# Attention front reordered and seven narrow routed tiles written out, in a fused attention and mixture-of-experts block

## The chip, the cores and the metric

The kernel runs on one core of one Trainium2 chip. The metric is the device time of one execution, in microseconds (us), lower is better. Five engines work side by side and meet through semaphores: TensorE (PE), VectorE (DVE), ScalarE (ACT), GpSimd (POOL) and SyncE (SP, which issues most DMAs).

## The reference

T = 2048 tokens (B = 4 sequences of L = 512), width D = 256. Two residual steps, each behind a layer norm and scaled with the tanh of a scalar gate:

```
# 1. autocorrelation attention: per sequence, over all 8 heads
corr = irfft(rfft(q) * conj(rfft(k)))          # q from norm(x), k and v from ctx
mean_value = corr.mean(heads, channels)         # [B, L]
_, index = top_k(mean_value.mean(axis=0), 6)    # six lags
tmp_corr = softmax(mean_value[:, index])
agg = sum_i roll(v, index[i]) * tmp_corr[:, i]
x = x + tanh(g_xattn) * (agg @ Wo.T + bo)
# 2. mixture of experts: 2 shared and 8 routed experts, hidden 1024, top 2
h = norm(x)
shared = sum_n gelu(h @ Wfc_sh[n].T) @ Wproj_sh[n].T
top_idx = top_k(sigmoid(h @ centroids.T + routing_bias), 2)
routed = sum_e combine[e] * (gelu(h @ Wfc_r[e].T) @ Wproj_r[e].T)
x = x + tanh(g_ffn) * (h + shared + routed)
```

## The kernel before, in words

The order of work on each engine is written out by hand; a counter (semaphore) stands between any two engines that depend on each other. An engine does its list strictly in order.

**Front** (attention). The correlation is computed by matrix products with folded halves. `Wk`, `Wq` are multiplied once (L507) into `wkq`; DVE converts it (L1032) and copies two bias vectors (L512, L515, L1034). Then, for each sequence b: `zjob` (L538) multiplies the context with `wkq`; `xntjob` (L552) transposes the normalised rows; from b = 1 on `bandjob(b-1)` (L567) multiplies both. ACT and DVE empty each PSUM bank in two halves (`zhalf`/`zevac`, `xnthalf`/`xntevac`, `bandhalf`/`bandevac`). The rows are normalised by DVE for b = 0 (`norm_first`, L1096); for b = 1 to 3 DVE takes the statistics (`norm`), and POOL does a Newton iteration of 12 small operations and one operation for each of the four row tiles (`normalised`, L430). Behind the first context product PE has `outproducts` (L523, L527: value and output weights, `wvo` and `ubias`), which DVE empties.

Each band goes to DRAM and comes back skewed (L346, L349, both on SP). `ps[0:36, 0]` sums the skewed bands (L602); after the fourth, ACT and DVE find lags and softmax (L899 to L1181), and a row goes to DRAM and back (L354, L358). PE meanwhile runs eight `ujob`s (L581, context times `wvo`), two of them ahead of the sum and six behind. `uevac` folds their results on DVE. `circulant(b)` (L1193 to L1195) prepares four matrices, and `mixjob(b)` (L621 to L630) mixes; `mixed` adds to the rows, and a second norm and `xtpair` (L646) give the operand of the experts.

**Conversions.** The expert weights come as 80 pieces of 256 KB, eight for an expert. For each, ACT writes a float16 high part (`high(p)`, L877) and DVE the rest (`low(p)`, L1110). Of these, FRONT = 24 are done in the front: four behind each band (b = 0, 1, 2), four behind the fourth, eight ahead of `circulant`. SP issues pieces between the bands' stores. The rest follows in the units of the first pass, by the list `PIECES`.

**First pass.** UNITS_A = 48 units m. In a unit PE does `up(m+3)` (L685) and `down(m)` (L705); ACT a gelu and a float16 copy (L927, L930); DVE the low part (`split`, L1236). A bank is added to the rows by DVE at the units in LAST (7, 15, 31, 47; `add_block`, L1376). Between them stand the routing steps: `logits`, `totals` (L665) and `places` (L669 to L671) on PE, and some sixty small DVE operations in units 10 to 21. POOL then scatters token numbers (L477) and gathers the rows of the routed tiles (L489); `turn` (L720) transposes them.

**Routed pass.** 23 tiles: 16 wide ones (256 rows) and seven narrow ones (128 rows), four groups each, with `rup` (L766) for the next tile beside `rdown` (L783). `routed_tiles` lays out this list for every engine: a hardware loop over pairs of tiles, its rest in straight line, and the same again for the narrow ones. The expert's number is read into a register (`expert`).

**Last pass.** UNITS_C = 16 units of the second shared expert. POOL gathers 32 result tiles (L497) into eight buffers, DVE adds them (`combine`, L1376) by the list `COMBINES`, and SP stores four output blocks of 512 KB (L378), the last behind everything.

## Time and profile before

| | us |
|---|---|
| median of 3 runs | 543.16 (542.12 to 544.4) |
| the profiled execution, its own time | 541.76 |
| its span, first to last instruction | 540.0 |
| PE busy | 490.7 (91%) |
| DVE busy | 268.6 (50%) |
| ACT busy | 262.4 (49%) |
| POOL busy | 164.0 (30%) |
| mean granted TensorE clock | 0.966 |

The span is shorter than the execution's own time by 1.76 us, which lie around it. Busy shares are means over stages with different limits.

### The profile page before, as it was taken

Reading aid. Unit: us, or ns where it says so; the run is one execution under the profiler, and the core shown is the slowest. Engines: PE = TensorE matmul, PEld = TensorE weight load, DVE = VectorE, ACT = ScalarE, POOL = GpSimd, SP = SyncE. Lnnn points to the kernel's source line nnn. Section 1 sums busy time; section 2 is a strip of 40 time slices with the busy share of each in tenths; the row PEclk is TensorE's granted clock in tenths of the full one; section 3 lists DMA queues with packets and bytes.
Section 4 is the critical chain, followed back from the end, with each engine's and each line's share of the span. In section 5 each row is a group of like instructions: output and inputs, shape, how many; then the busy total and the mean of one; then the engine's idle time right before and its main releaser. Section 6 shows DMA issues by size and latency. Waiting matters only on the chain.

```text
span 540.0 us, 10922 instructions
## 1 busy us (share of the span) xinstructions
PE 490.7 (91%) x3700; PEld 373.6 (69%) x3701; DVE 268.6 (50%) x598; ACT 262.4 (49%) x514; POOL 164.0 (30%) x256
## 2 busy tenths in 40 slices
PE   5988786799998999998999999999999998899892
PEld 5466373355765666666888898888888977776562
DVE  1876659756655897756333233322233222223754
ACT  0367233323742688874555555555455444445430
POOL 2484000157700277743111121111200101005772
PEclk9989997799998999999999999999999998999987
DMA  7916634111410077463011111111111121002444
GB/s 233 323 43 202 217 98 163 39 40 39 121 56 2 22 213 236 119 195 100 12 50 50 47 39 58 39 58 39 49 40 50 31 51 26 24 30 79 127 138 126
DMA packets 31787, 48.93 MB, mean 91 GB/s; under 512 B 5892, under 2 KB 16164, under 8 KB 31752
## 3 DMA queue, kind: packets, MB, share of 16 engines
q1 hardware_dynamic: 25016, 36.85, 21.3%
q0 software_dynamic: 5072, 11.47, 7.7%
q8 instruction: 22, 0.36, 0.3%
q10 hardware_dynamic: 1664, 0.15, 0.2%
q14 instruction: 13, 0.11, 0.1%
HBM read 37.79 MB, written 10.66 MB: 90 GB/s over the span
## 4 chain that ended last, share of the span: by engine, by line
PE 77%; DVE 9%; POOL 5%; DMA 3%; ACT 3%; issue 3%; SPq 0%; DVEq 0%; ACTq 0%; POOLq 0%
PE ps L766 20%; PE ps L783 19%; PE ps L685 15%; PE ps L705 12%; POOL wr L430 3%; PE ps L581 2%; DVE xres L1376 2%; PE ps L720 2%; DMA band_d<-wr 1%; DVE xres L1207 1%; PE ps L628 1%; ACT hs L930 1%; DVE wr L1110 1%; DVE stats L1040 1%; ACT ps L927 1%
## 5 line engine op out<-in xcount | busy, mean ns | idle before, releaser
L1236 DVE SCALAR_TENSOR_TENSOR hs<-ps,hs 128x512 f16<-128x512 f32 (+1 forms) x156 | 100.2, 642 | 220.7 <-ACT hs L930 220.6
L927 ACT ACTIVATE ps<-ps 128x512 f32<-128x512 f32 (+1 forms) x156 | 84.8, 544 | 125.8 <-PE ps L685 72.8
L766 PE MATMUL ps<-rt,wr 128*128 128x256 f16 (+1 forms) x1104 | 123.0, 259 | 7.1 <-DVE hs L1236 3.9
L930 ACT ACTIVATE hs<-ps 128x512 f16<-128x512 f32 (+1 forms) x156 | 87.1, 559 | 63.9 <-PE ps L783 61.8
L783 PE MATMUL ps<-wr,hs 128*128 x936 | 117.4, 274 | 0.1
L766 PEld LDWEIGHTS ps<-rt,wr 128*128 x1104 | 98.5, 98 | 22.7 <-issue 11.1
L783 PEld LDWEIGHTS ps<-wr,hs 128*128 128x128 f16 x936 | 89.5, 98 | 11.7 <-issue 0.2
L489 POOL DMA_INDIRECT rt<-yn_d,gidx x39 | 37.6, 963 | 185.6 <-PE ps L720 177.9
L685 PE MATMUL ps<-xt,wr 128*128 128x512 f16 x192 | 49.3, 398 | 1.8 <-DVE xt L1230 1.8
L477 POOL DMA_INDIRECT tok_d<-tok,place x32 | 36.2, 1130 | 48.0 <-DVE place L1333 38.6
L705 PE MATMUL ps<-ws,hs 128*128 128x256 f16 x384 | 47.2, 275 | 2.3 <-DVE xres L1376 2.3
L705 PE MATMUL ps<-wr,hs 128*128 128x256 f16 x384 | 48.5, 277 | 0.3 <-DVE xres L1376 0.3
L685 PE MATMUL ps<-xt,ws 128*128 128x512 f16 x192 | 47.2, 385 | 0.0
L705 PEld LDWEIGHTS ps<-wr,hs 128*128 128x128 f16 x384 | 37.8, 99 | 13.0 <-issue 1.5
L705 PEld LDWEIGHTS ps<-ws,hs 128*128 128x128 f16 x384 | 37.7, 99 | 12.8 <-issue 3.0
L497 POOL DMA_INDIRECT rt<-yslot_d,slots x32 | 31.4, 980 | 42.3 <-DMA yslot_d<-stage 29.2
L685 PEld LDWEIGHTS ps<-xt,wr 128*128 128x128 f16 x192 | 19.3, 102 | 20.7 <-issue 3.6
L685 PEld LDWEIGHTS ps<-xt,ws 128*128 128x128 f16 x192 | 19.1, 99 | 17.2 <-issue 1.1
L1110 DVE SCALAR_TENSOR_TENSOR wr<-stage,wr 128x512 f16<-128x512 f32 x44 | 29.1, 686 | 3.1 <-ACT wr L877 3.0
L877 ACT ACTIVATE wr<-stage 128x512 f16<-128x512 f32 x44 | 26.0, 623 | 0.8 <-DVE wr L1110 0.8
L433 POOL DMA_DIRECT2D yn_d<-wr x4 | 3.3, 828 | 53.1 <-ACT wr L914 52.2
L538 PE MATMUL ps<-wr 128*128 128x512 f32 x32 | 17.4, 695 | 0.0
(225 smaller groups left out, 457.8 us busy)
## 6 DMA issues: line engine op xcount, KB each, us to landing
stage<-in_W SPq DMA_DIRECT2D x48, 256.0 KB, 3.2
wr<-in_W SPq DMA_DIRECT2D x20, 256.0 KB, 3.3
yslot_d<-stage SPq DMA_DIRECT2D x16, 256.0 KB, 2.1
xt<-in_W SPq DMA_DIRECT2D x12, 256.0 KB, 3.5
wr<-in_ctxT SPq DMA_DIRECT2D x4, 512.0 KB, 10.1
xres<-in_x SPq DMA_DIRECT2D x4, 512.0 KB, 10.1
yn_d<-wr POOLq DMA_DIRECT2D x4, 512.0 KB, 3.6
out_y<-xres SPq DMA_DIRECT2D x4, 512.0 KB, 3.4
```

The source lines that it names most:

```text
L477: pool.indirect_dma_start(tok_d, bass.IndirectOffsetOnAxis(place[:, n, k:k + 1], 0), tok[:, n:n + 1], None).then_inc(s.tok_out, 16)
L489: pool.indirect_dma_start(xs[:, j % RR, h, :], None, yn_d, bass.IndirectOffsetOnAxis(gidx[:, a:a + 1], 0)).then_inc(xsin[j % RR], 16)
L497: pool.indirect_dma_start(gat[:, c % 8], None, yslot_d, bass.IndirectOffsetOnAxis(slots[:, tile_of(c), c % 2:c % 2 + 1], 0)).then_inc(gin[ ...
L685: last = mm(ps[:, m % RH, :], wtile(w, a, k, f * P, P), xt[:, c, k, b * L:(b + 1) * L], start=(j == 0), stop=(j == 5))
L705: last = mm(out, hs[:, m % RH, a, t * P:(t + 1) * P], vtile(w, c, f), start=(opens and j == 0 and t % 2 == 0), stop=(m in LAST and j == 2) ...
L766: last = mm(ps[:, n % RH, f * cols:(f + 1) * cols], wtile(w, a, k, (FU * g + f) * P, P), xst[:, j % RR, c, k, 0:cols], start=(m == 0), sto ...
L783: last = mm(ps[:, YBANK + j % RR, h * D:(h + 1) * D], hs[:, n % RH, a, f * cols + h * P:f * cols + (h + 1) * P], vtile(w, c, FU * g + f), ...
L877: act.activation(weights_of(p)[:, 0, :], stage_of(p), ACT.Copy, scale=SC).then_inc(s.piece_high, 1)
L927: act.activation(ps[:, n % RH, 0:cols], ps[:, n % RH, 0:cols], ACT.Gelu, scale=1.0 / (SC * SC)).then_inc(s.g_ready, 1)
L930: act.activation(hs[:, n % RH, 0, 0:cols], ps[:, n % RH, 0:cols], ACT.Copy, scale=SC).then_inc(s.hi_done, 1)
L1110: v.scalar_tensor_tensor(out=w[:, 1, :], in0=stage_of(p), scalar=SC, in1=w[:, 0, :], op0=ALU.mult, op1=ALU.subtract).then_inc(s.piece_low, 1)
L1236: v.scalar_tensor_tensor(out=hs[:, n % RH, 1, 0:cols], in0=ps[:, n % RH, 0:cols], scalar=SC, in1=hs[:, n % RH, 0, 0:cols], op0=ALU.mult, o ...
```

## The change

Front, PE and ACT: `wkq` and `zbias` are converted by ACT and not by DVE; the second bias product becomes `keybias`, behind the bands. `outproducts` moves behind the bands too, `wvo` is copied by ACT. SP loads rows ahead of context and the value weights behind three of the four pairs. POOL's row operation takes another form, with two more small operations for its shift. The first 16 pieces (FRONT = 2 * 8) are loaded and converted in another order: ACT does 0 to 3 ahead of the fourth band's copy, 4 to 7 ahead of the sum, 8 to 11 ahead of `uhalf(3)` and 12 to 15 behind it; DVE does 0 to 7 in one run ahead of the softmax. One `ujob` stands ahead of the last sum and seven behind. First pass: `totals`, `places`, `logits`, the routing steps and `turn` move, and `PIECES` now spreads 64 pieces. The narrow tiles have no loop. Last pass: `COMBINES` changes, and the last output block is stored in two halves.

```
-FRONT = 3 * NPIECE
+FRONT = 2 * NPIECE
-PIECES = [0] * 4 + [1] * 7 + [0] * 8 + [2] * 20 + [1] + [1] * 8
+PIECES = [0] * 3 + [1] * 7 + [0] * 2 + [1] * 5 + [2] * 22 + [0] + [1] * 8
-COMBINES = [0] * 3 + [3, 2] * 6 + [2]
+COMBINES = [0] + [2] * 14 + [4]
...
-            with eng.Fori(0, LOOPN) as i:
-                for j in range(WIDE, WIDE + RR):
-                    body(i, j, j % RR > 0)
-            for j in range(WIDE + LOOPN * RR, TILES):
-                body(0, j, j > WIDE + LOOPN * RR)
+            for j in range(WIDE, TILES):
+                body(0, j, True)
...
@@ sync @@
+            rows_in(0)
+            context(0)
+            rows_in(1)
+            context(1)
+            rows_in(2)
+            context(2)
+            weight(2, "Wv", s.w2_in)
+            weight(3, "WoT", s.w2_in)
+            rows_in(3)
+            context(3)
...
-            for p in range(SHORT):
-                piece(p)
-            sp.wait_ge(s.ubias_done, 1)
-            for p in range(SHORT, RING):
+            for p in range(RING):
                 piece(p)
             for b in range(B):
...
-                for p in range(RING + 4 * b, RING + 4 * (b + 1)):
-                    piece(p)
+            for p in range(RING, FRONT):
+                piece(p)
...
+            end = added(UNITS_A + UNITS_C - 1)
+            out(2 * TB, 3 * TB, combined(2 * TB - 1))
+            out(3 * TB, 4 * TB, combined(4 * TB - 1))
+            out(0, TB, combined(6 * TB - 1))
+            out(TB, TB + 2, end - 1)
+            out(TB + 2, 2 * TB, end)
...
@@ gpsimd @@
+            def shifts(b):
+                t = slice(b * TB, (b + 1) * TB)
+                plink(pool.tensor_tensor(rstd[:, t, 3], mv[:, t, 0], rstd[:, t, 2], ALU.mult))
+                plink(pool.tensor_scalar(rstd[:, t, 3], rstd[:, t, 3], -1.0, None, ALU.mult))
             def normalised(b):
                 newton(b, b - 1)
+                shifts(b)
...
-                    pool.tensor_scalar(xn[:, n % (2 * TB), :], xres[:, n, :], mv[:, n, 0:1], rstd[:, n, 2:3], ALU.subtract, ALU.mult)
+                    pool.tensor_scalar(xn[:, n % (2 * TB), :], xres[:, n, :], rstd[:, n, 2:3], rstd[:, n, 3:4], ALU.mult, ALU.add)
...
@@ tensor @@
             for b in range(B):
                 zjob(2 * b)
                 zjob(2 * b + 1)
-                if b == 0:
-                    outproducts()
...
             bandjob(B - 1)
-            ujob(0)
-            ujob(1)
+            keybias()
             pe.wait_ge(s.xnt_taken, 4 * B)
...
-            for q in range(2, NT // 2):
+            outproducts()
+            for b in range(B - 1):
+                gsumjob(b)
+            ujob(0)
+            gsumjob(B - 1).then_inc(s.gsum_done, 1)
+            for q in range(1, NT // 2):
                 ujob(q)
...
+                if m == 12:
+                    totals()
+                if m == 13:
+                    places()
                 down(m)
...
-                if m == 9:
+                if m == 8:
                     logits()
-                if m == 13:
-                    totals()
-                if m == 14:
-                    places()
-                if m in (UNITS_A - 4, UNITS_A - 3):
-                    turn(0, m - (UNITS_A - 4))
+                if m in (UNITS_A - 5, UNITS_A - 3):
+                    turn(0, (m - (UNITS_A - 5)) // 2)
...
@@ scalar @@
+            act.wait_ge(s.prod_done, 1)
+            act.activation(wkq.rearrange("p k d -> p (k d)"), ps[:, 0, :], ACT.Copy, scale=0.5).then_inc(s.wkq_ready, 1)
+            act.wait_ge(s.zbias_done, 1)
+            act.copy(zbias, ps[:, 2, 0:2]).then_inc(s.zbias_ready, 1)
...
                 if b:
                     bandhalf(b - 1)
-                    for p in range(4 * (b - 1), 4 * b):
-                        high(p)
+                    if b == B - 1:
+                        for p in range(SHORT):
+                            high(p)
             bandhalf(B - 1)
+            act.wait_ge(s.wvo_done, 1)
+            act.copy(wvo.rearrange("p k d -> p (k d)"), ps[:, 6, :]).then_inc(s.wvo_ready, 1)
...
+                if m in (UNITS_A - 4, UNITS_A - 2):
+                    columns(0, (m - (UNITS_A - 4)) // 2)
                 if m + AHEAD < UNITS_A:
                     gelu(0, m + AHEAD)
...
@@ vector @@
             norm_first()
             norm(1)
...
+            for p in range(RING):
+                low(p)
             v.wait_ge(s.crow_ready, 1)
...
-            uevac(1)
+            uevac(0)
             v.wait_ge(s.exp_done, 1)
...
+            uevac(1)
             uevac(2)
+            for p in range(RING, RING + SHORT):
+                low(p)
             uevac(3)
-            for p in range(16, FRONT):
+            for p in range(RING + SHORT, FRONT):
                 low(p)
...
@@ vector, first pass @@
+                if m in (UNITS_A - 4, UNITS_A - 2):
+                    tlow(0, (m - (UNITS_A - 4)) // 2)
...
+                if m == 9:
+                    balance()
                 if m == 10:
                     sigmoids()
                     best()
                     lowest(oh1)
                 if m == 11:
                     strike()
                     best()
                     lowest(oh2)
                     both_choices()
+                if m == 12:
+                    advantage()
+                    spread_totals()
                 if m == 14:
+                    place_tokens()
+                    place_experts()
                 if m == 15:
+                    choose_slots()
                 if m == 16:
+                    choose_more()
                 if m == 17:
+                    slots_of(0, oh1)
+                    slots_of(1, oh2)
+                    slot_places()
                 if m == 18:
+                    expert_table()
                 if m == 19:
+                    expert_table_ends()
                 if m == 20:
                     weigh()
```

## Rows read from the trace of the kernel before

**Rows 1.** The page, part 4: share of the chain that ended last, by engine.

```profile
PE 77%; DVE 9%; POOL 5%; DMA 3%; ACT 3%; issue 3%; SPq 0%; DVEq 0%; ACTq 0%; POOLq 0%
```

**Rows 2.** The chain in order of time, front: start us, us, what.

```profile
12.64 1.32 DVE stats L1040 x4
...
23.67 4.85 POOL wr L430 x4
...
48.50 3.47 PE ps L567 x16
...
57.94 5.33 DMA band_d<-wr
63.28 2.70 DMA wr<-band_d
...
67.95 11.32 PE ps L581 x48
81.20 4.81 DVE wr L1110 x8
86.94 2.08 PE ps L628 x2
```

**Rows 3.** POOL's groups by form, 20 to 130 us: names, count, busy us, mean ns.

```profile
L430 POOL TENSOR_SCALAR wr<-xres,mv,rstd 128x256 f32<-128x256 f32 x12 | 15.9, 1336 | 0.3
L446 POOL TENSOR_SCALAR wr<-xres,rstd 128x256 f32<-128x256 f32 x8 | 4.4, 558 | 0.2
```

**Rows 4.** Timeline of the front: start us, us, engine, instruction, idle before.

```profile
12.30 6.62 PE L538 MATMUL ps<-wr 128*128 128x512 f32 x8
18.76 1.89 PE L523 MATMUL ps<-xt 128*128 128x256 f32 x8
20.22 0.20 POOL L419 TENSOR_TENSOR rstd<-rstd 128x4 f32<-128x4 f32 x1 [15.82 <-DVE rstd L1053]
22.22 3.60 PE L538 MATMUL ps<-wr 128*128 128x512 f32 x8
60.73 1.91 PE L602 MATMUL ps<-wr 128*36 128x512 f32 x4
```

**Rows 5.** Timeline of PE where the routing stands in the first pass.

```profile
163.66 0.38 PE L665 MATMUL ps<-rt 128*128 128x1 f32 x2 [2.60 <-DVE rt L1269]
173.10 1.53 PE L705 MATMUL ps<-wr,hs 128*128 128x256 f16 x12 [0.17 <-DVE xres L1376]
```

**Rows 6.** Stages: busy us of PE, PEld, DVE, ACT, POOL; granted clock; DMA; GB/s.

```profile
164.00:168.00 4.00, 4.00 (x20) 2.13 (x17) 1.12 (x4) 1.18 (x2) 0.00 (x0) 0.63 0.02 4
173.66:177.31 3.65, 3.65 (x29) 2.48 (x27) 3.24 (x17) 1.70 (x3) 0.00 (x0) 1.00 0.00 0
```

**Rows 7.** Timeline of PE at the way into the routed pass.

```profile
251.01 0.63 PE L720 MATMUL ps<-identf,rt 128*128 128x128 f32 x4 [1.31 <-DVE rt L1402]
254.85 5.41 PE L766 MATMUL ps<-rt,wr 128*128 128x256 f16 x48 [0.59 <-DVE wr L1110]
```

**Rows 8.** Timeline of PE, the first products of three narrow tile steps.

```profile
451.53 1.39 PE L766 MATMUL ps<-rt,wr 128*128 128x128 f16 x12 [1.82 <-DVE hs L1236]
459.24 1.10 PE L766 MATMUL ps<-rt,wr 128*128 128x128 f16 x12 [0.33 <-DVE rt L1402]
467.51 1.12 PE L766 MATMUL ps<-rt,wr 128*128 128x128 f16 x12 [1.36 <-DVE hs L1236]
```

**Rows 9.** Timeline of PE and DVE in the last pass.

```profile
512.58 2.19 PE L705 MATMUL ps<-ws,hs 128*128 128x256 f16 x12 [2.31 <-DVE xres L1376]
526.72 3.42 DVE L1376 SCALAR_TENSOR_TENSOR xres<-rt,wt,xres 128x256 f32<-128x256 f32 x6
533.47 1.54 DVE L1376 SCALAR_TENSOR_TENSOR xres<-ps,gates,xres 128x512 f32<-128x512 f32 x2
```

**Rows 10.** The page, part 6: DMA issues, count, KB each, us to landing.

```profile
yslot_d<-stage SPq DMA_DIRECT2D x16, 256.0 KB, 2.1
out_y<-xres SPq DMA_DIRECT2D x4, 512.0 KB, 3.4
```

More of the change, by code:

```diff
@@ L560, in bandjob @@
                 if b < 2:
-                    pe.wait_ge(s.prod_taken, 4)
+                    pe.wait_ge(s.zbias_ready, 1)
                 else:
@@ L1128, in _ @@
                     bandevac(b - 1)
-                    for p in range(4 * (b - 1), 4 * b):
-                        low(p)
+            bandevac(B - 1)
+            v.wait_ge(s.v1_done, 1)
+            link(v.tensor_copy(v1, ps[:, 1, 0:2]))
             v.wait_ge(s.csum_done, KD * B)
@@ L1157, in _ @@
             link(v.tensor_scalar(gates[:, 1:2], gates[:, 3:4], 1.0 / SC, None, ALU.mult))
-            for p in range(12, 16):
-                low(p)
-            uevac(0)
             v.wait_ge(s.const_ready, 4)
```

125 lines of the change are left out of this document (52 added, 73 removed).

## The prediction

> **What bounds the kernel now.** First the chain of waits by engine: three quarters of it is PE [rows 1]. So an edit pays where PE stands still, where it runs at the lower clock, or where the chain leaves it. Then the chain in order of time: in the front it leaves PE three times. POOL's row operations hold the last transposes until 47.4 us; the last band's way through DRAM (57.94 to 65.98) holds the last sum; DVE's eight conversions (81.20 to 86.01) hold the first mix at 86.94 [rows 2]. Then the timeline behind the front: PE stands 2.6 us at a routing step [rows 5], 1.9 us at the entry of the routed pass [rows 7], and at three narrow steps [rows 8]. In the last pass it stands 2.3 us once, and its end hangs on DVE's adds and a store [rows 9, 10].
>
> **The front, part by part.** The start: PE's context product begins at 12.30 [rows 4], behind DVE's conversion and both bias products. Now ACT converts. The product was done at 9.2 (the first bias product started at 9.23 in the chain); a table load and a copy of 1.9 us together give 11.2. Those first eight matmuls still run at half pace (6.62 us against 3.60 later, the 1.2 GHz level [rows 4]), so they end at 17.8, and the first transposes at 18.9, with the value products gone from there.
>
> Rows: DVE started its statistics at 12.64 [rows 2] and freed POOL at 20.22 [rows 4], 7.6 us later. The rows' DMA is now issued ahead of 512 KB of context and DVE has nothing ahead of it; I take 9 us for their arrival (bounds: 7.3 by the rate of the stretch, 12.6 as before). So POOL starts at 16.5.
>
> POOL: a batch took 12 small operations, 3.4 us, and four row operations of 1.22 or more, 4.85 us [rows 2, 3]. The new form stands in the trace elsewhere: 0.56 us on the same shape, with DVE busy beside it [rows 3]. Two small operations more are 0.56. A batch becomes 3.4 + 0.6 + 2.3 = 6.3 us, and three end at 22.8, 29.1 and 35.4, where they ended at 28.5, 36.8 and 47.4.
>
> The Trainium skill speaks against this term: in "GPSIMD Engine Reference", section 4.1, an elementwise operation with one input runs at about line rate on GpSimd. Both forms have one tensor input, so by the page neither would be cheaper. This trace disagrees: 1336 against 558 ns [rows 3].
>
> PE: the second transposes run at 22.9 to 23.9. Behind them stand four bands of 3.47 [rows 2], two context pairs of 3.6 [rows 4], two transposes of 1.05: 23.2 us, and a microsecond for starts. The fourth band ends at 48.0, PE-bound; before it ended at 55.4 (48.50 and two bands of 3.47). So of POOL's 12 us only 7.4 arrive.
>
> The last sum: the band's evacuation takes 1.5 us, and the store to DRAM took 2.15 us for the other bands, but 5.33 for the fourth, which also waited for four piece issues of 0.43 and shared the queue with their 1 MB [rows 2]. Now no piece is under way: 49.5 + 2.2 + 2.7 = 54.4 us. But PE has `keybias` (0.9), the value products (1.89 and half as much, 2.9 [rows 4]), four sums of 0.95 [rows 4] and one `ujob` (a sixth of 11.32, 1.9 [rows 2]) ahead of the last sum: 48.0 + 0.9 + 2.9 + 3.5 + 1.9 + 0.9 = 58.1. It ended at 67.95; 9.8 us are won, now PE-bound.
>
> Behind it: seven `ujob`s of 1.89 in place of six end at 71.3 (79.27 before). ACT's and DVE's evacuation, 1.9 us as before: 73.2. Then four conversions in place of eight: 2.4 us in place of 4.8 [rows 2]; circulant 0.9: the first mix at 76.5, where it was 86.94. DVE's run of eight conversions ahead of the softmax ends at about 59.2, half a microsecond behind the sum's copy; the softmax and the round trip through DRAM (20 us of cover less the same 8 as before) end at 71.6, still hidden by the conversions. SP's eight piece issues stand ahead of that round trip, but they follow the conversions and end near 60, before the row is ready at 64.6. **Front: 10.4 us won** (bounds 7, if the rows come late and POOL's form gives nothing, and 12).
>
> **The conversions moved.** Eight pieces leave the front for the first pass: on DVE 8 x 0.6 = 4.8 us, on ACT as much. A unit of PE takes 2.6 us; DVE's split and two pieces take 3 x 0.6 = 1.8. So as an average they are hidden. Not where the routing stands: before, its units had no pieces, now they have one or two. From 173.66 to 177.31 two routing steps and one split filled DVE for 3.65 us [rows 6], and the new unit 14 holds both steps, a split and a piece: 4.2 us in a unit of 2.6. The add at unit 15 comes behind them, 1.5 us late, and PE's next down product waits for it: 1.7 us where it was 0.17 [rows 5]. Against that `totals` moves: DVE's choice ends 4.1 us behind the `up` product, which now has a down and an up product (2.6 us) behind it before PE waits: 1.5 in place of 2.60 [rows 5]. `logits` one unit earlier meets the last DVE low part: 0.4. Idle time: 1.1 won, 1.9 lost. Clock: before, the 2.6 us pause was followed by a granted clock of 0.63 for 4 us [rows 6], 1.5 us lost; two shorter pauses may bring none or two such stretches. I take **0.4 us lost** (bounds: 2.5 won, 6 lost, the latter if every unit from 14 to 20 is late by 1.4 us beyond what AHEAD = 3 units absorb).
>
> **Routed entry.** The second `turn` waited 1.31 us for the first one's low part, and the first routed product 0.59 us for the last piece [rows 7], whose `high` stood behind both `columns`. With two units between the turns both go: **1.9 us won** (0 to 2.5). What is late next is the split, 0.7 us, as before.
>
> **Narrow tiles.** Seven steps; the loop held four. The pause before a step's first product is 1.82 at the jump back and 1.36 at the exit, against 0.33 between two steps of one body [rows 8]. DVE's and ACT's waits there end earlier than PE starts, so the pause belongs to the jump. (1.82 - 0.4) + (1.36 - 0.4) = **2.3 us won** (bounds: 0, and 4 with the clock dip behind 451.53, where 12 products took 1.39).
>
> **Last pass.** In the unit of the first add, two combines in place of three stand ahead of it: 0.55 off the 2.31 us pause [rows 9]. Adds at the end: from unit 12 on DVE has ten combines of 0.58, 5.9 us, where it had nine and waited for the last gathers. Starting 0.5 earlier (526.2), they end at 532.0, and the last add ends at 533.7, against 535.0 (533.47 + 1.54) [rows 9]: 1.3 won. The store: 512 KB land in 3.4 us, 256 KB in 2.1 [rows 10], and the first half leaves 0.75 us earlier: 1.0 won. **2.3 us** (bounds 0.5, and 5 if PE's pause no longer ends in products of 2.19 us at the lower clock [rows 9]).
>
> **Sum.** 10.4 - 0.4 + 1.9 + 2.3 + 2.3 = 16.5. Against the profiled execution's own time, 541.76 (span 540.0 and 1.76 around it), that is 525.3; the median of the runs is 1.4 higher, which gives 526.7. I say 526.
>
> **The rivals.**
> - *POOL's new form costs what the old one did* (1.22). The page cited above says so; the row says 0.56. A batch is then 8.8 us, the third ends at 43, and two bands and the fourth's end follow at 51.4: 3.4 us of the front are lost, 529.5. Chance 0.08.
> - *The clock stays up.* Pauses of 1.3 us left it alone [rows 7], those of 1.8 and 2.3 did not [rows 8, 9]. If the new ones (1.5 and 1.7 at the routing, 1.75 in the last pass) stay on the safe side, 1.7 + 1.85 us more are won: 522. Chance 0.17.
> - *DVE becomes the bound from unit 14 to 24.* Its backlog over these units adds up to 7.6 us (units 14 to 17, 19 with four microseconds of work each), and PE's lead covers about 6. If small operations come out slower beside POOL's scatters, the add at 15 is 3 us late and later down products wait too: 5 us, 531.5. Chance 0.15.
> - *The loop and the end give nothing*: straight-line steps pause as long, the last store is bound by its latency: 530. Chance 0.04.
> - *The other side: the conversions of the first pass.* For 22 units ACT and DVE do two pieces each. If piece and split together fill more than a unit of PE, every one of these units gets longer. The front's gain and the rest (16.5 us) are eaten from 0.75 us a unit on, that is from 3.4 us of DVE work in a unit that by the rows has 1.8; slower by 0.5% needs 0.9 us, 546 and more. Against it: before, 20 units had two pieces, with PE full. Chance 0.03, and 0.03 for an end within 0.5%.
>
> **How the numbers follow.** The forecast has 0.50, with its own range 523 to 530. With the rivals the range goes from 520.5 (clock up, and the front at its best) to 533 (DVE the bound): about 0.1 lies on either side. 0.5% is 2.7 us, about what a measurement can tell from no change. Faster 0.94, same 0.03, slower 0.03.
>
> **What would show it.** Right: POOL's row operations at 0.56 to 0.6 us; the fourth band's end near 48 and no DMA wait ahead of the last sum; the first mix at 75 to 78 us; no pause over 0.6 us between narrow steps; the last store's issue near 1.3 us behind the half before it. Wrong: a mix later than 80 us; row operations at 1.2; PE pauses over 2 us in units 14 to 24; more than 1 us between narrow steps; a chain through conversions in units 17 to 38.

## The result, with the profile after

The changed kernel takes 519.8 us (median of 4 runs, 519.4 to 520.1) where the kernel before takes 542.8 (4 runs, 542.1 to 544.4): a ratio of 0.957, 95% interval 0.955 to 0.960. That is 23.0 us won, where 16.5 were forecast. The direction was right; the time lies 0.7 us below the low end of the range (520.5). The profiled execution took 520.13, with a span of 518.4 us at a mean granted clock of 0.982 (before 0.966); the profiled one before took 541.76, so the two traces have 21.6 of the 23.0 us to explain, and the rest is the spread of the runs.

To find the place of the difference, the same instruction is looked up in both timelines, and the shift between the two is followed through the program:

| instruction | before | after | shift | won in this stage | forecast |
|---|---|---|---|---|---|
| first mixing product | 86.94 | 73.30 | 13.6 | 13.6 | 10.4 |
| a down product behind the routing | 209.79 | 198.58 | 11.2 | -2.4 | -0.4 |
| first routed product | 254.85 | 241.62 | 13.2 | 2.0 | 1.9 |
| start of the last pass | 484.25 | 466.48 | 17.8 | 4.5 | 2.3 |
| end of the last add | 535.01 | 513.94 | 21.1 | 3.3 | 1.3 |
| end of the span | 540.0 | 518.4 | 21.6 | 0.5 | 1.0 |

The front of the kernel after, in its timelines (start us, us, engine, line, instruction, idle time before it and what ended it); these rows answer to [rows 2, 4]:

```profile
7.64 1.41 DVE L1066 BATCH_NORM_STATS2 stats<-xres 128x6 f32<-128x256 f32 x4 [7.64 <-DMA xres<-in_x]
11.20 5.48 PE L559 MATMUL ps<-wr 128*128 128x512 f32 x8
15.33 0.20 POOL L431 TENSOR_TENSOR rstd<-rstd 128x4 f32<-128x4 f32 x1 [10.95 <-DVE rstd L1079]
21.62 1.09 PE L573 MATMUL ps<-identf,wr 128*128 128x128 f32 x8 [0.63 <-POOL wr L449]
...
45.27 0.95 PE L536 MATMUL ps<-wr,xt 128*128 128x1 f32 x8
...
54.54 1.05 PE L623 MATMUL ps<-wr 128*36 128x512 f32 x2
55.52 12.35 PE L605 MATMUL ps<-wr 128*128 128x256 f32 x56
70.02 1.12 PE L648 MATMUL ps<-wr,rt 128*128 128x512 f32 x2 [2.15 <-DVE wr L1172]
73.30 2.08 PE L655 MATMUL ps<-wr 128*128 128x512 f32 x2 [2.15 <-DVE wr L1225]
```

From 11.20 to 67.9 us PE has one pause over half a microsecond. The fourth band ends where L536 (the key bias) begins, and the last sum (54.54) waits for nothing. GpSimd's groups by form (names, count, busy us, mean ns, idle) show what its row operations cost now [rows 3]:

```profile
L463 POOL TENSOR_SCALAR wr<-xres,rstd 128x256 f32<-128x256 f32 x12 | 7.0, 592 | 0.3
L449 POOL TENSOR_SCALAR wr<-xres,rstd 128x256 f32<-128x256 f32 x12 | 6.5, 558 | 0.3
```

PE's timeline where the routing stands [rows 5], and the stage windows over it (window; its length; busy us of PE, PEld, DVE, ACT, POOL; granted clock; DMA share; GB/s) [rows 6]:

```profile
146.75 0.38 PE L692 MATMUL ps<-rt 128*128 128x1 f32 x2 [2.00 <-DVE rt L1299]
146.99 1.83 PE L732 MATMUL ps<-wr,hs 128*128 128x256 f16 x12
148.61 2.77 PE L712 MATMUL ps<-xt,wr 128*128 128x512 f16 x6
...
161.90 1.52 PE L732 MATMUL ps<-wr,hs 128*128 128x256 f16 x12 [2.06 <-DVE xres L1408]
```

```profile
146.00:150.00 4.00, 3.25 (x18) 2.14 (x19) 2.95 (x10) 0.52 (x1) 0.00 (x0) 0.74 0.00 0
150.00:154.00 4.00, 4.00 (x26) 2.78 (x25) 1.31 (x2) 1.80 (x4) 0.00 (x0) 0.83 0.26 70
...
162.00:166.00 4.00, 4.00 (x31) 2.84 (x30) 3.76 (x11) 1.22 (x3) 0.00 (x0) 1.00 0.21 63
```

Two pauses of 2 us stand where one of 2.60 stood, and six up products take 2.77 us behind the first one, against 1.46 at the full clock. Behind the second one the clock stays at 1.00. Two smaller pauses are new as well: 0.49 us ahead of `logits`, and 0.76 earlier in the first pass. `PIECES` now begins with unit 3 instead of 4, and this unit's conversion on DVE (L1136) stands ahead of the low part of the second sequence's transposed rows:

```profile
118.28 0.69 DVE L1136 SCALAR_TENSOR_TENSOR wr<-stage,wr 128x512 f16<-128x512 f32 x1
120.22 1.47 PE L712 MATMUL ps<-xt,wr 128*128 128x512 f16 x6 [0.76 <-DVE xt L1260]
```

At the same place PE waited 0.17 us before (at 133.28). At the end, in the timelines of PE and DVE [rows 8, 9]:

```profile
435.18 1.13 PE L793 MATMUL ps<-rt,wr 128*128 128x128 f16 x12 [0.46 <-issue]
449.88 1.10 PE L793 MATMUL ps<-rt,wr 128*128 128x128 f16 x12 [0.48 <-issue]
493.85 1.53 PE L732 MATMUL ps<-ws,hs 128*128 128x256 f16 x12 [1.35 <-DVE xres L1408]
495.21 1.46 PE L712 MATMUL ps<-xt,ws 128*128 128x512 f16 x6
...
511.81 0.48 DVE L1408 SCALAR_TENSOR_TENSOR xres<-rt,wt,xres 128x256 f32<-128x256 f32 x1 [0.25 <-DMA rt<-yslot_d,slots]
512.40 1.54 DVE L1408 SCALAR_TENSOR_TENSOR xres<-ps,gates,xres 128x512 f32<-128x512 f32 x2
```

No narrow step waits longer than 0.6 us. The pause in the last pass is 1.35 us where it was 2.31, with full-rate products behind it.

### The profile page after: what moved, and what is told of

Read it like the earlier page. It is cut to its first block, busy times and chain, and to the rows that moved or that the text cites. A ratio compares the mean times of both kernels' runs of the same rounds, so it can differ in the third digit from the quotient of the medians.

```text
span 518.4 us, 10829 instructions
## 1 busy us (share of the span) xinstructions
PE 482.1 (93%) x3700; PEld 368.4 (71%) x3701; DVE 267.8 (52%) x596; ACT 263.1 (51%) x517; POOL 155.2 (30%) x262
## 4 chain that ended last, share of the span: by engine, by line
PE 79%; DVE 11%; ACT 3%; issue 3%; POOL 2%; DMA 2%; SPq 0%; POOLq 0%; DVEq 0%
PE ps L793 21%; PE ps L810 20%; PE ps L712 13%; PE ps L732 11%; PE ps L588 3%; PE ps L605 2%; PE ps L747 2%; DVE xres L1408 1%; DVE xres L1237 1%; PE ps L559 1%; POOL rt L514 1%; PE ps L655 1%; DVE hs L1266 1%; ACT hs L965 1%; ACT ps L962 1%
## 5 line engine op out<-in xcount | busy, mean ns | idle before, releaser
L793 PE MATMUL ps<-rt,wr 128*128 128x256 f16 (+1 forms) x1104 | 121.1, 257 | 3.9 <-issue 2.6
L712 PE MATMUL ps<-xt,wr 128*128 128x512 f16 x192 | 50.4, 404 | 2.3 <-DVE xt L1260 2.3
L732 PE MATMUL ps<-wr,hs 128*128 128x256 f16 x384 | 47.6, 274 | 2.2 <-DVE xres L1408 2.2
L1136 DVE SCALAR_TENSOR_TENSOR wr<-stage,wr 128x512 f16<-128x512 f32 x44 | 28.9, 687 | 0.4 <-DVE rt L1332 0.3
L452 POOL DMA_DIRECT2D yn_d<-wr x4 | 3.3, 826 | 52.9 <-ACT wr L951 52.0
L1136 DVE SCALAR_TENSOR_TENSOR wr<-wr 128x512 f16<-128x512 f32 x28 | 18.1, 686 | 0.9 <-ACT wr L909 0.9
## 6 DMA issues: line engine op xcount, KB each, us to landing
wr<-in_ctxT SPq DMA_DIRECT2D x4, 512.0 KB, 10.6
```

The source lines that it names most:

```text
L712: last = mm(ps[:, m % RH, :], wtile(w, a, k, f * P, P), xt[:, c, k, b * L:(b + 1) * L], start=(j == 0), stop=(j == 5))
L732: last = mm(out, hs[:, m % RH, a, t * P:(t + 1) * P], vtile(w, c, f), start=(opens and j == 0 and t % 2 == 0), stop=(m in LAST and j == 2) ...
L793: last = mm(ps[:, n % RH, f * cols:(f + 1) * cols], wtile(w, a, k, (FU * g + f) * P, P), xst[:, j % RR, c, k, 0:cols], start=(m == 0), sto ...
L1136: v.scalar_tensor_tensor(out=w[:, 1, :], in0=stage_of(p), scalar=SC, in1=w[:, 0, :], op0=ALU.mult, op1=ALU.subtract).then_inc(s.piece_low, 1)
```

## The experiments

Each kernel is the one before or after with the edit shown. A loss or gain is that of the medians; where the shift in the profiled runs differs, both are given, since single executions of one kernel lay up to 4.6 us apart (the kernel before, 538.95 to 543.58 in one group). Where two traces are compared, one thing differs by itself from execution to execution: where PE's slow stretches fall. It is said below where it matters.

**GpSimd's form, undone in the kernel after.** `shifts` is dropped for the front's batches.

```
-  pool.tensor_scalar(xn[...], xres[:, n, :], rstd[:, n, 2:3], rstd[:, n, 3:4], ALU.mult, ALU.add)
+  pool.tensor_scalar(xn[...], xres[:, n, :], mv[:, n, 0:1], rstd[:, n, 2:3], ALU.subtract, ALU.mult)
```

> The changed kernel with POOL's row operation of the front in its old form (subtract the mean, multiply), and without the two small shift operations. Theory: the form itself is cheap or dear. Then a batch takes 3.4 + 4.9 = 8.3 us in place of 6.2, the third ends near 40 in place of 34, and as PE had waited only 0.6 us for POOL, PE's front ends 2 to 3 us later: 521.8 to 522.8, with row operations at 1.22 us again. Rival: the old 1.22 us came from the traffic beside it in the old order, not from the form; then the row operations stay near 0.55 us and the time stays at 519.8 or 0.3 below it.

Measured: 522.8 us, ratio 0.965 (0.962 to 0.969); 3.0 us lost. GpSimd's group, and the second transposes on PE:

```profile
L448 POOL TENSOR_SCALAR wr<-xres,mv,rstd 128x256 f32<-128x256 f32 x12 | 14.5, 1220 | 0.3
```

```profile
23.60 1.97 PE L572 MATMUL ps<-identf,wr 128*128 128x128 f32 x8 [3.14 <-POOL wr L448]
```

The same shape, the same engine, the same neighbours: 1220 ns with subtract and multiply, 558 with multiply and add. GpSimd loses 8 us over twelve operations; the first mix comes 3.4 us later (76.70 for 73.30), and the medians show 3.0.

**The same form alone, in the kernel before.**

> The kernel before with POOL's new form alone (and its two small operations a batch). Theory: a batch falls from 8.3 us to 6.3, the last rows are ready near 39 in place of 47.4, and PE's front, which stood 2.7 and 1.5 us for POOL, ends 4 to 5 us earlier; the way through DRAM and the conversions stay: 538 to 539. Rival: the form costs the same, 542.8; second rival: the fourth band's store is held by the pieces of the third, so that less than 2 us arrive, 541.

Measured: 537.7 us, ratio 0.991 (0.989 to 0.993); 4.8 us won. In its timeline of PE the first mix starts at 83.27 (86.94 before), and two waits of the old order still stand:

```profile
60.90 1.92 PE L609 MATMUL ps<-wr 128*36 128x512 f32 x2 [3.80 <-DMA wr<-band_d]
83.27 2.07 PE L635 MATMUL ps<-wr 128*128 128x512 f32 x2 [4.56 <-DVE wr L1202]
```

**The load order, undone in the kernel after.** Context again ahead of its rows, and the value weights in between.

```
-  rows_in(0); context(0); rows_in(1); context(1); rows_in(2); context(2); weight(2); weight(3); rows_in(3); context(3)
+  context(0); rows_in(0); weight(2); weight(3); context(1); rows_in(1); context(2); rows_in(2); context(3); rows_in(3)
```

> The changed kernel with the loads in the old order (context 0, rows 0, the value weights, then pairs). Theory: the surplus of the front comes from the rows, which landed at 7.6 us and not at the 9 I had taken; DVE and POOL start with them and PE stands only 0.6 us. With the old order rows 0 land near 11.5, POOL starts near 19, and the whole front is 3 to 4 us later: 523 to 524. Rival: PE is the bound of the front whatever POOL does, and 520 to 520.5 results.

Measured: 524.1 us, ratio 0.967 (0.965 to 0.969); 4.3 us lost. The rows land at 10.6, GpSimd starts at 18.29 and the first mix at 76.65: 3.4 us later than after.

**Form and load order together, in the kernel before.** Each batch's rows ahead of its context, the value weights where they were.

> The kernel before with GpSimd's multiply-and-add form and with each batch's rows of x loaded ahead of its context (the value weights keep their place, and so do the conversions, the value products and the order of the sums on TensorE). With the form alone the first rows land at 11.3 and the fourth batch of bands ends at 53.3; the first mix starts at 83.3. Theory: the rows land at 7.6 and give GpSimd its start 3 to 3.7 us earlier, of which the bands show 2 to 3.3 (TensorE then has its own work, 42.6 us from 9.8, as in the kernel after, and 2.9 for value products in between): mix at 80.5, total 534.9 (534 to 536); what is left of the front's 13.7 us, 6 to 8, is then the order behind the bands: sums ahead of the u products, conversions out of the way. Rival (load order worth nothing here, since the pair of z products and GpSimd wait for other things): 537.7 as with the form alone.

Measured: 538.0 us, ratio 0.992 (0.989 to 0.995): no more than the form alone. The theory failed, and DVE's timeline says why:

```profile
7.68 0.37 DVE L1036 TENSOR_TENSOR wr<-wr 128x8 f32<-128x8 f32 x2
9.62 0.69 DVE L1039 TENSOR_SCALAR wr<-ps 128x512 f32<-128x512 f32 x1 [1.57 <-PE ps L514]
12.75 0.16 DVE L1041 COPY wr<-ps 128x4 f32<-128x4 f32 x1 [2.43 <-PE ps L522]
12.83 1.39 DVE L1047 BATCH_NORM_STATS2 stats<-xres 128x6 f32<-128x256 f32 x4
```

The statistics no longer wait for the rows. They stand behind a copy that waits for PE's key-bias products until 12.75. In the kernel before itself this copy (12.48) was already the last thing ahead of them, and with the form alone the copy came at 11.02 and the rows at 11.35. So the rows' arrival had at most 0.3 us to give: loading earlier opens one of two gates, and the other one opens no earlier.

**The second gate, closed in the kernel after.** The conversion of the z weights and the z bias go back to DVE, ahead of its statistics.

```
-  act.activation(wkq, ps[:, 0, :], ACT.Copy, scale=0.5);  act.copy(zbias, ps[:, 2, 0:2])
+  v.tensor_scalar(wkq, ps[:, 0, :], 0.5, None, ALU.mult);  v.tensor_copy(zbias, ps[:, 2, 0:2])
```

> The kernel after with one thing changed: the conversion of the z weights and the copy of the z bias stand again on DVE, ahead of its first row statistics, and not on ScalarE. Theory (two gates stand ahead of GpSimd in the front, the rows' arrival and DVE's waits for TensorE's first products; the change opens both at once, which is why either alone was worth nothing): DVE waits for TensorE until 11.3 and starts its statistics at 11.5 instead of 7.6, GpSimd starts at 19.2 instead of 15.3, and the front is 2.5 to 3.9 us longer, as with the old load order: 523.2 (522.3 to 524.2). Rival (the rows' arrival is the only gate that counts, and what was left of the front's gain came from the order behind the bands): 519.8 to 520.8.

Measured: 523.3 us, ratio 0.965 (0.961 to 0.969); 3.5 us lost. GpSimd starts at 18.30 for 15.33, the first mix at 76.67. Either gate closed by itself costs the same 3.4 us of the front as the other: the gain belongs to the pair.

**The sums behind two u products, in the kernel after.**

```
-  gsumjob(0..2); ujob(0); gsumjob(3); ujob(1..7)
+  ujob(0); ujob(1); gsumjob(0..3); ujob(2..7)
```

> The kernel after with one thing changed: two u products stand on TensorE ahead of the four band sums, as before, instead of one ahead of the last sum alone. Theory: the last sum comes one u product, 1.9 us, later (57.5 for 55.6), and with it the softmax and the round trip through DRAM; these had the cover of the u products and of DVE's conversions, so the first mix is 0 to 1 us later: 519.8 to 520.8. Rival (the round trip sets the first mix, and so the order of the sums carries a part of the gain): 1.9 us or more: 521.7 and over.

Measured: 523.1 us, ratio 0.964 (0.960 to 0.968); 2.4 us longer in the profiled run, 3.3 in the medians. The rival's size, by neither mechanism. The first mix comes 2.0 us later, of which 0.5 stood already at the key bias (45.81 for 45.27), ahead of the edit. PE's timeline has a pause that the kernel after doesn't have:

```profile
62.74 7.17 PE L605 MATMUL ps<-wr 128*128 128x256 f32 x32 [1.41 <-DVE wr L1173]
75.34 2.08 PE L656 MATMUL ps<-wr 128*128 128x512 f32 x2 [2.15 <-DVE wr L1226]
```

DVE's softmax steps (58.32 to 61.4) now stand ahead of the evacuation of the first u products, so PE waits for a bank; the circulant that releases the mix has DVE's conversions ahead of it, not the round trip, as in the kernel after. The order of the sums counts through DVE's queue, for 1.4 to 1.5 us in this trace; the rest of the medians' 3.3 isn't placed.

**The routing: no conversions in units 10 to 16**, in the kernel after (`PIECES = [0]*3 + [1]*7 + [0]*7 + [2]*26 + [1]*5`).

> The changed kernel with no conversions in units 10 to 16 and two a unit from 17 to 42, one a unit to the end. Theory: two pauses (2.0 us at totals, 2.1 us behind unit 15) come from DVE's queue, in which each piece adds 0.6 us ahead of the routing steps: both get 0.6 to 1.2 us shorter, 518.3 (517.5 to 519). Rival: the routing steps alone fill DVE (3 us in unit 14), the pauses stay as they are: 519.8.

Measured: 519.0 us, ratio 0.958 (0.955 to 0.960); 0.8 in the medians, 1.5 in the spans. The pause at the down product of unit 16 fell from 2.06 to 1.23 us, which is the 0.8 of the medians. The pause at `totals` is 1.70, and no window from 146 to 166 shows a clock under 1.00. Neither is the edit's doing. The slow stretch hasn't gone: it stands a dozen microseconds earlier, behind the products of `logits`, with windows at 0.77 (134 to 138 us) and 0.81 (138 to 142):

```profile
135.17 1.81 PE L712 MATMUL ps<-xt,wr 128*128 128x512 f16 x6
136.77 2.76 PE L732 MATMUL ps<-wr,hs 128*128 128x256 f16 x12
```

Three runs that left the routing alone (GpSimd's old form, DVE's conversions, the old combines) show the same: the slow stretch behind `logits`, then 1.70 at `totals` and full rate behind it, as in the last of them here. Those with full rate behind `logits` have 2.00 at `totals` and the slow stretch there. From `logits` until `places` the two patterns take the same time to 0.2 us (18.12 us in the kernel after, 17.92 with the old combines).

```profile
148.48 0.38 PE L692 MATMUL ps<-rt 128*128 128x1 f32 x2 [1.70 <-DVE rt L1299]
```

**The routing: `totals` and `places` behind the down product of their unit** instead of ahead of it.

> The changed kernel with totals behind down(12) and places behind down(13) on PE, as before relative to the down product; DVE's order is the new one. Theory: DVE is the bound in these units; PE stands 0.7 us at totals in place of 2.0, but the add of unit 15 comes when DVE has it, so PE only stands longer there (over 2.5 us); what is won is the 1.6 us of products at the lower clock behind totals, if at all: 518.2 to 519.8. Rival: the pause at totals is PE's own order, and all of it is won: 516.5.

Measured: 517.2 us, ratio 0.953 (0.949 to 0.957), with 0.9 us between the spans: the gain is between 0.9 and 2.6 us. The pause at `totals` is 0.39 us, 1.6 less, and the 2.06 at unit 16 stays. The clock is 1.00 behind `totals`, but the slow stretch stands behind `logits` here too (0.88 and 0.69 from 134 to 142 us). The span shows only 0.9 because this execution's first mix was 1.4 us late (74.69), of which 0.7 was left by 105 us.

**Both, and one routing step of DVE a unit later.**

```
+  if m == 14: place_tokens()
+  if m == 15: place_experts()      # and every later step one unit on
```

> The changed kernel with totals and places behind the down products, place_experts in unit 15 behind the add, everything after it a unit later, and no pieces in units 10 to 16. Theory (DVE's queue makes both pauses): the add of unit 15 has nothing ahead of it but one short step and a split, PE stands under 1 us at totals and about 0.2 us behind unit 15, and the clock stays up: 3.5 to 5 us won, 515 to 516.5. Rival: the backlog only moves to units 17 to 22, where each has two pieces and a routing step, and PE stands there: 518 to 520.

Measured: 515.8 us, ratio 0.951 (0.947 to 0.955), span 514.2. It beats both kernels. Both pauses are gone in PE's timeline, 3.4 us of the 4.2 between the spans. The other 0.9 had come by 105 us, ahead of the edit. The slow stretch is there, behind `logits` (0.67 and 0.90 from 134 to 142 us), so the expected full clock didn't come, and the gain is pauses alone:

```profile
147.26 0.38 PE L692 MATMUL ps<-rt 128*128 128x1 f32 x2 [0.39 <-DVE rt L1299]
157.60 1.53 PE L732 MATMUL ps<-wr,hs 128*128 128x256 f16 x12 [0.24 <-DVE xres L1408]
```

**That kernel, and DVE's last four conversions of the front behind the circulants.**

> The spread kernel (routing products behind the down products, one routing step moved a unit, no conversions in its units) with one more edit: DVE's last four conversions of the front (2.4 us, at 69.9 to 72.3 in the kernel after) stand behind the four circulants instead of ahead of them. In the trace of after the first mix starts 73.30, released by the third circulant operation at 72.95, while TensorE is free from 70.9. Theory: the first mix starts at 70.9 and all that follows moves up by 2.3 us, since the conversions then lie beside the mixing products: 513.5 (513 to 514.3) where the spread kernel had 515.8. Rival (the rows of the round trip aren't there yet, or the conversions then hold DVE's adds of the first mix as long): 515 to 516.

Measured: 514.5 us, ratio 0.948 (0.944 to 0.952), span 512.8: the fastest version here, 1.3 us in the medians and 1.4 in the spans ahead of the kernel it was made from. PE's timeline:

```profile
71.72 1.69 PE L655 MATMUL ps<-wr 128*128 128x512 f32 x2
84.55 1.09 PE L673 MATMUL ps<-identf,wr 128*128 128x128 f32 x8 [3.21 <-DVE wr L1247]
```

The first mix no longer waits for DVE and starts 1.7 us earlier, but the conversions now delay the norm behind it: the transposes wait 3.21 us where they waited 2.26, and start 1.1 earlier. By the next mixing products (104.29, against 104.12 in the kernel it was made from) nothing is left, with more slow products in between (0.63 for 0.75 in the window from 88 to 94 us). The 1.4 us between the spans come later: this execution has no slow stretch behind `logits` (1.00 from 134 to 142), which is worth 1.7, and 0.3 more of pause at `totals`. So it isn't shown that the edit made the gain.

**The narrow tiles' loop, put back into the kernel after.**

```
-  for j in range(WIDE, TILES): body(0, j, True)
+  with eng.Fori(0, LOOPN) as i: ...        # two tiles in the body, two rounds; three tiles behind it
```

> The changed kernel with the loop over the narrow tiles put back. Theory: of the 4.3 us that the narrow stage became shorter, 2.5 are pauses at the jump and 1.8 are products that ran slower behind them, and all of it belongs to the loop: 524 (523.3 to 524.5), the stage back at 58 us. Rival: only the jump's two pauses, 2.3 us, are the loop's, the rest came from another state of the clock: 522.

Measured: 524.6 us, ratio 0.967 (0.962 to 0.971); 4.8 us lost. Two of PE's pauses there:

```profile
439.07 1.10 PE L796 MATMUL ps<-rt,wr 128*128 128x128 f16 x12 [1.86 <-DVE hs L1269]
455.02 1.12 PE L796 MATMUL ps<-rt,wr 128*128 128x128 f16 x12 [1.36 <-DVE hs L1269]
```

The same 1.8 and 1.4 us stand at the jump back and at the exit as in the kernel before [rows 8]; the profile names DVE, but the straight-line kernel has the same DVE work and waits 0.5. The jump isn't the only thing that the loop brings at these two places: the first tile of a loop body and the first one behind the loop read the present tile's expert number into a register once more (`follows` is false), which the straight line doesn't. Jump and extra read weren't told apart.

The stage windows over all seven steps, of the kernel after, of this one and of the kernel before:

```profile
412.80:466.32 53.52, 50.99 (x567) 42.64 (x565) 14.57 (x35) 25.66 (x71) 3.78 (x4) 1.00 0.13 36
413.76:471.61 57.85, 52.50 (x566) 43.21 (x564) 14.58 (x35) 25.71 (x71) 3.78 (x4) 1.00 0.12 33
426.10:484.08 57.98, 52.88 (x566) 44.09 (x564) 14.56 (x35) 25.68 (x71) 3.78 (x4) 0.97 0.12 33
```

Putting the loop back costs 4.3 us here: 2.8 of idle time, and 1.5 in products that take longer at a clock of 1.00 throughout. So the expected cause of these 1.5, a lower clock behind the 1.8 us pause, is refuted; what lengthens them stays open.

**The loop removed from the kernel before.**

> The kernel before with one thing changed: the seven narrow routed tiles stand without a loop. The kernel after with this loop put back took 4.8 us more. Theory: the loop is worth the same in either kernel, 4.3 to 4.8 us (2.5 of it pauses, 1.3 products at half rate behind the 1.82 us pause, the rest ahead of it): 538.2 (537.8 to 538.8). Rival, my forecast's size (2.3, pauses alone): 540.6.

Measured: 536.7 us, ratio 0.990 (0.985 to 0.995); 5.3 us won (by the interval 3 to 8), 4.5 in the spans. The last pass starts 3.8 us earlier although the routed pass began 0.7 later; the narrow stage gives 4.4 (53.6 us for 58.0). In the last pass PE's pause is shorter and full-rate products follow it:

```profile
508.40 1.52 PE L702 MATMUL ps<-ws,hs 128*128 128x256 f16 x12 [1.94 <-DVE xres L1373]
```

**The old combines in the kernel after** (`COMBINES = [0]*3 + [3, 2]*6 + [2]`), and **the new ones in the kernel before**.

> The changed kernel with the combines in the old order. Theory: three combines ahead of the add at unit 39 make PE's pause 2.3 us again, and behind it come two product groups at the lower clock (1.7 us more); with the start three units later: 522.0 to 522.8. Rival: only the 0.6 us of the third combine arrives (520.4), the clock staying up.

> The kernel before with one thing changed: its last pass adds the combined rows by the list of the kernel after (none in the first unit, two in each of fourteen, four in the last). Theory: the last pass has two ends that lie close together, TensorE's and the queue of 32 indirect gathers on GpSimd, one each 1.27 us. The old list holds gathers up for their buffers (6 to 7 us idle in the trace of before), makes the pause before the last pass's unit 8 2.31 us and with it the half-rate stretch behind it (1.67 us of slower products). With the new list the pause is about 1.35 us, no slow stretch follows, and the last add ends where the gathers end: 484.3 + 2.4 + 40.9 + 3 + 0.5 + 1.6 = 532.7 against 535.0, so 2.3 to 2.7 us won: 540.2 (539.7 to 540.8). Rival (the clock's dip there belongs to the narrow tiles and not to the list, and the list is worth its part of the pause alone, 0.5 to 1): 541.8 to 542.4.

Measured: 523.7 us, ratio 0.965 (0.962 to 0.969), 3.9 us lost, 3.3 in the span; and 538.8 us, ratio 0.994 (0.991 to 0.997), 3.2 us won, 3.6 in the span. With the old list in the kernel after, PE's row, DVE's last rows and GpSimd's gathers (its group: busy, mean ns, idle and its releasers) read:

```profile
494.46 1.53 PE L732 MATMUL ps<-ws,hs 128*128 128x256 f16 x12 [1.94 <-DVE xres L1408]
511.55 1.07 DVE L1408 SCALAR_TENSOR_TENSOR xres<-rt,wt,xres 128x256 f32<-128x256 f32 x2 [1.59 <-DMA rt<-yslot_d,slots]
514.63 0.48 DVE L1408 SCALAR_TENSOR_TENSOR xres<-rt,wt,xres 128x256 f32<-128x256 f32 x1 [1.00 <-DMA rt<-yslot_d,slots]
```

```profile
L514 POOL DMA_INDIRECT rt<-yslot_d,slots x32 | 31.3, 977 | 41.4 <-DMA yslot_d<-stage 28.7 <-issue 6.7 <-DVE xres L1408 5.9
```

The gathers wait 5.9 us for buffers that DVE has yet to add, where the new list leaves 0.9. With the new list they run back to back, one each 1.25 to 1.35 us from 468.88 on, and the 32nd lands at 511.8, 2 us behind PE's last product. So this queue ends the last pass, with PE close by, and what the old list cost was mostly there: the last add ends 2.8 us later (516.75), PE's last product only 0.6. In the kernel before, the new list moves the last add by 2.9 us as well, counted from the start of the last pass.

The kernel before with and without loop and with the new list, and the kernel after (no loop, new list), give PE's pause in the last pass as a table, and what the clock did behind it:

| | old list | new list |
|---|---|---|
| with the loop | 2.31, slower products | 1.72, full rate |
| without it | 1.94, full rate | 1.35, full rate |

For the slow case, the stage windows of the kernel before over its last pass:

```profile
508.00:514.00 6.00, 3.69 (x25) 2.27 (x24) 4.34 (x9) 2.06 (x4) 4.71 (x5) 0.93 0.59 179
514.00:520.00 6.00, 6.00 (x33) 3.48 (x32) 2.25 (x5) 1.52 (x3) 4.12 (x5) 0.78 0.38 103
```

Behind the 2.31 us pause two groups took 2.19 and 2.47 us instead of 1.53 and 1.46: 1.7 us. Either edit takes this away from PE. It is not the loop as such that sets the pause: with the loop put back into the kernel after it is 1.35, as without. The 0.37 between the columns' upper and lower cells goes with a gap of 0.48 us on DVE ahead of its add, which both kernels in the first row have (ending at 511.68 and 510.34 us) and the other traces don't; its cause stays open.

And of the 1.7 us on PE little reaches the end. Counted from the start of the last pass, the last add ends after 50.9 us in the kernel before, after 50.2 without its loop and after 50.4 in the kernel after with the old list, both at full rate. With the new list it is 48.1 and 47.6. So pause and clock together are worth 0.5 to 0.8 us at the end, and the list 2.8.

**One last store instead of two, in the kernel after.**

> The kernel after with one thing changed: the last 512 KB of the output go out in one store behind the last add instead of in two of 256 KB. Theory (the first of the two stores leaves 0.8 us before the end and the second is shorter, 2.2 against 3.3 us from issue to landing): 0.5 us from the trace's difference, 1.0 by my forecast: 520.3 to 520.8.

Measured: 521.4 us (519.6 to 522.4), ratio 0.962 (0.956 to 0.967), an interval that overlaps that of the kernel after: inconclusive as a time. The profile decides more: from the end of the last add to the end of the span it has 4.42 us (514.38 to 518.8), the kernel after 4.46, and the kernel before with the new combines, also with one store, 4.4. The split is worth nothing that can be seen; the 0.5 us against the kernel before (4.99) goes with the list: with the old list and two stores it is 4.95 (516.75 to 521.7).

## Why the prediction was right in direction and too small

**Front: 10.4 forecast, 13.6 measured (bounds 7 to 12).** The mechanisms held: the row operations cost 0.56 us, PE became the bound of the bands, no store or piece delayed the last sum, and four conversions instead of eight stand ahead of the mix. Three sizes were off. The step "I take 9 us for their arrival" failed: the rows landed at 7.64, near the bound of 7.3, and GpSimd started at 15.33 for 16.5; the second transposes ran at 21.62 for 22.9 (1.3 us). "A microsecond for starts" failed: from there to the fourth band's end PE took 23.8 us for 25.1, with no gaps, so the band ended at 45.4 for 48.0 (1.3 more). And from the last sum's end (55.6) to the mix it was 17.7 us for 18.4 (0.7). Between them, the step "48.0 + ... = 58.1" was right in its length, 10.1 forecast and 10.2 measured (four sums of 0.95 were booked as 3.5 in it and took 3.8). The first eight z products were read as running at the 1.2 GHz level; their pace is that, but the recorded clock is 1.00, before and after (last section).

What the forecast didn't see is how the front's parts hang together. Form, load order and the move of the conversions each put the first mix 3.4 us later when taken out of the kernel after (3.0 to 4.3 in the medians); form and load together won only 4 when put into the kernel before. From the first mix at 82.94 of that pair to 73.30, the rest reads off the two timelines: 3.4 for DVE's gate (shown by closing it), 2.4 for four conversions fewer (a wait of 4.56 became 2.15), and 3.4 for the wait on the fourth band's way through DRAM, which is gone. These last two are read from the traces, not tried alone; 0.4 stays unplaced. The value products' move behind the bands was never tried alone either, and this account leaves it at nothing.

**Conversions moved: -0.4 forecast, -2.4 measured (bounds +2.5 to -6).** The forecast named both pauses and had both too short: 2.00 at `totals` for 1.5, 2.06 at unit 16 for 1.7, `logits` 0.49 for 0.4. Together the pauses are 0.95 us longer than forecast. The step "two shorter pauses may bring none or two such stretches", booked as 0.4 us of gain, failed: one stretch stayed, 2.77 and 1.83 us for groups of 1.46 and 1.47, 1.7 us together, which is what the stretch behind the 2.60 us pause had cost. And the sum had put at nothing what the moved pieces do elsewhere in the first pass: the one in unit 3 holds the low part of the second sequence's rows, a pause of 0.76 us where 0.17 stood, 0.6 more (read from the trace, not tried). These three make 1.95 of the 2.0 missing. Taking the pause at `totals` away did not take the slow stretch away, it stood behind `logits` then; spreading the routing gave 4 us back, 3.4 of it pauses.

**Routed entry: 1.9 forecast, 2.0 measured.** Both waits are gone.

**Narrow tiles: 2.3 forecast, 4.5 measured (bounds 0 to 4).** The pause was rightly put down to the loop, against the releaser that the profile names; that it is the jump, and not the extra register read, isn't shown. The pauses came about as forecast: PE's idle time in the stage fell from 5.1 to 2.5 us. The step that failed is the sum, which counted two pauses and put at nothing that the products between them would get shorter: PE's busy time fell from 52.9 to 51.0, 1.9 us. The rival's condition, a lower clock behind the 1.82 us pause, explains little of it. With the loop put back into the kernel after, the clock stayed at 1.00 and the products were still 1.5 us longer; so about 0.4 may be the clock's, and what lengthened the rest stays open. Both directions of the experiment give 4.3 to 4.4 us for the stage (4.8 and 5.3 in the medians).

**Last pass: 2.3 forecast, 3.3 + 0.5 measured (bounds 0.5 to 5).** The step "ten combines of 0.58, starting 0.5 earlier" failed: it reasoned the list's value from DVE's backlog, 1.3 us, and the queue of gathers was not in the sum. By the runs the list alone moves the last add by 2.8 us in either kernel, through that queue, and goes with 0.5 more behind the add. The remaining 0.5 us are the shorter pause and the clock: it stayed up, as the rival had it, but the 1.7 us that this gave PE hardly reached an end that the gathers set. The step "the first half leaves 0.75 us earlier: 1.0 won" failed: the store gave nothing.

**The rivals.** That the new form costs as much as the old fell. By the Trainium skill, "GPSIMD Engine Reference", section 4.1, both forms would run at about line rate; the two runs of the form disagree, 1220 against 558 ns. "The clock stays up" was half right: in the last pass, where it hardly paid, and not at the routing. DVE as the bound of units 14 to 24 showed in its first place only, the add at unit 15. The other side, DVE work of more than 3.4 us a unit throughout, didn't come.

**The range.** The sum gave 526.7, and 526 was said. The range's low end was one rival on top of a front that was "at its best" by little. Four of five terms came out above the forecast's value or at it, and two of them (front, narrow) above their own bounds. The front, the narrow tiles and the last pass were priced as their visible waits, and what stood beside these waits (two gates in one queue, longer products, the queue of gathers) was not in the sum. That the time missed the range by only 0.7 us is luck in part: the conversions' term was off by 2.0 us the other way.

## What to carry to other kernels

Before crediting an earlier load, look what else its first consumer's engine has ahead of it: two gates in one in-order queue are worth nothing singly and the full sum together. Follow a pause's price to the stage's end: 1.7 us of slower products on PE and a shorter pause were worth at most 0.8 us together where a queue of gathers ended the stage. Before a missing slow stretch is booked as an edit's gain, look for it ahead of the edit's place. A hardware loop of two rounds over short steps can cost more than its code is worth: where PE pauses at the jump and the exit, ask how long the straight-line steps wait for the same producer, and compare the products' busy time too.

## What the hardware showed that I had not expected

GpSimd's tensor-scalar operation on 128x256 f32 with two per-partition operands takes 1.22 us as subtract and multiply and 0.56 us as multiply and add.

A pause's length alone doesn't say whether the granted clock falls behind it. In the last pass 2.31 us was followed by a lower clock and 1.94 was not. In the narrow tiles 1.82 was (0.73 in the kernel before with the new combines, from 452 to 458 us), and 1.86, with the loop put back into the kernel after, was not (1.00 over the stage). At the routing 2.00 us was followed by 0.74, and 2.06 us fifteen microseconds later by 1.00. And the stretch behind `logits` (0.77) came after a pause of 0.49 us only, with 96 short products behind it.

In the first 20 us PE works at half pace while the record of the granted clock says 1.00: the first eight 128x256 products take 3.78 us (at 6.06), eight of the same shape 1.97 later (at 46.08). Where this ends differs between executions. The first pair of z products takes 5.48 us in the kernel after and 6.62 before [rows 4], but 3.7 in four other runs with the same front as the kernel after (the spread routing, no conversions in its units, the old combines, one store), and 3.68 in the kernel before without its loop. Little is won by it: PE then waits 2.0 to 2.6 us for DVE ahead of the next pair. With DVE's conversions, PE's timeline has a slow group behind such a wait, and there the record does say 0.50 (18 to 22 us). First the stage window of the kernel after over its slow pair, then PE's timeline of the kernel with DVE's conversions:

```profile
12.00:16.00 4.00, 4.00 (x7) 1.63 (x6) 3.79 (x19) 0.47 (x1) 0.49 (x3) 1.00 1.08 380
```

```profile
10.47 3.70 PE L559 MATMUL ps<-wr 128*128 128x512 f32 x8
19.82 4.52 PE L559 MATMUL ps<-wr 128*128 128x512 f32 x6 [1.99 <-DVE wr L1097]
```

Eight of these products take 3.6 us at the full rate. Why record and pace disagree, and why the slow stretches move, is not settled.
